# A gated cross-attention block: rsqrt iterations, LayerNorm products and weight halves change engines during the first six pairs

## The diff under test

For the first six pairs the Newton steps run on VectorE, in three instructions each, where GpSimd took four, and the norm and the halves of q and k follow at once; both LayerNorm products of these pairs go to GpSimd. The low halves of the six later weight pieces are made by GpSimd, under a semaphore of their own. For all pairs k's high half is made by VectorE between the norm and q's high half, where ScalarE made it. After the first six pairs VectorE does the first LayerNorm product ahead of the sum of squares, where it came after the guess.

```diff
 # TensorE and SyncE wait for w_rest where they waited for w_lo (pieces 2 to 7)
 # ScalarE
-            def k_high(s):
-                act.wait_ge(S["norm_done"], s.done())
-                wait(act, S["kT_done"], s.done(1, 32))
-                for a in range(2):
-                    last = nc.scalar.activation(kz_rows(0, a), k32(a), ACT.Copy)
-                last.then_inc(S["hi_k"], 1)
...
-                if filling(s.back(1)):
-                    run(k_high, s.back(1))
                 run(exps, s.back(2), 1)
-                if not filling(s.back(1)):
-                    run(k_high, s.back(1))
 # VectorE
+            def newton(s, n):
+                dve.wait_ge(S["seeded"] if n == 0 else S["newton"], s.done() if n == 0 else s.part(n, NEWTON))
+                v.tensor_tensor(nt[:, :], half_ms[:, :], rqk[:, :], ALU.mult).then_inc(S["nt1"], 1)
+                dve.wait_ge(S["nt1"], s.part(n + 1, NEWTON))
+                v.tensor_tensor(nt[:, :], nt[:, :], rqk[:, :], ALU.mult).then_inc(S["nt2"], 1)
+                dve.wait_ge(S["nt2"], s.part(n + 1, NEWTON))
+                v.scalar_tensor_tensor(out=rqk[:, :], in0=nt[:, :], scalar=-1.5, in1=rqk[:, :],
+                                       op0=ALU.add, op1=ALU.mult).then_inc(S["newton"], 1)
+            def k_high(s):
+                dve.wait_ge(S["norm_done"], s.done())
+                wait(dve, S["kT_done"], s.done(1, 32))
+                for a in range(2):
+                    last = v.tensor_copy(kz_rows(0, a), k32(a))
+                last.then_inc(S["hi_k"], 1)
+            def norm_and_halves(s):
+                run(qk_norm, s)
+                run(k_high, s)
+                run(q_high, s)
+                run(q_low, s)
             def emit(s):
                 if not is_first(s):
                     run(first_stats, s)
                     run(first_mean, s)
+                    if not filling(s):
+                        run(first_norm, s)
                 run(sums_of_squares, s.back(1))
                 run(half_means, s.back(1))
                 run(guess, s.back(1))
-                if not is_first(s):
-                    run(first_norm, s)
+                if filling(s.back(1)):
+                    for n in range(NEWTON):
+                        run(newton, s.back(1), n)
+                    norm_and_halves(s.back(1))
                 run(y_lo, s.back(4))
...
                 ffn_event(s.back(2), 2)
-                run(qk_norm, s.back(1))
-                run(q_high, s.back(1))
-                run(q_low, s.back(1))
+                if not filling(s.back(1)):
+                    norm_and_halves(s.back(1))
                 ffn_event(s.back(2), 3)
-                run(second_norm, s.back(3))
+                if not filling(s.back(3)):
+                    run(second_norm, s.back(3))
                 ffn_event(s.back(2), 4)
                 ffn_event(s.back(2), 5)
-                split_more(s)
 # GpSimd
+            def split_weights(i):
+                pool.wait_ge(S["w_hi"], i + 1)
+                g.tensor_tensor(pieces[i][2], staged(i), pieces[i][1].bitcast(F32), ALU.subtract).then_inc(S["w_rest"], 1)
...
                 run(rstd, s, ve1, rstd1, "1")
-                run(newton, s.back(1), 0)
-                run(newton, s.back(1), 1)
-                run(newton, s.back(1), 2)
+                if filling(s):
+                    run(first_norm, s)
+                if filling(s.back(1)):
+                    run(k_low, s.back(1))
+                else:
+                    for n in range(NEWTON):
+                        run(newton, s.back(1), n)
                 h_rest(s.back(2), 1)
                 run(variance, s.back(3), mv2, ve2, "2")
                 run(rstd, s.back(3), ve2, rstd2, "2")
-                run(k_low, s.back(1))
+                if filling(s.back(3)):
+                    run(second_norm, s.back(3))
+                if not filling(s.back(1)):
+                    run(k_low, s.back(1))
                 h_rest(s.back(2), 3)
                 h_rest(s.back(2), 5)
+                for i in split_in_slot(s):
+                    split_weights(i)
```

More of the change, by code:

```diff
@@ L218, in flamingo_block @@
         names = """x_in0 x_in1 x_in2 x_in3 c_in0 c_in1 c_in2 c_in3 w_in0 w_in1 gate_in out_stored
-            zeroed kz_zeroed ident_made const_made w_hi w_lo tanh_g gate_half
+            zeroed kz_zeroed ident_made const_made w_hi w_lo w_rest tanh_g gate_half
             bn1 mv1_done ve1_done rstd1_done xn_done tr_done tT_hi_done tT_lo_done qk_done v_done
@@ L249, in split_in_slot, with split_before @@
             return [QKV_PIECES + 2 * s.q - 2, QKV_PIECES + 2 * s.q - 1]
+        def split_before(eng, i):
+            eng.wait_ge(S["w_lo"], min(i, QKV_PIECES))
+            if i > QKV_PIECES:
+                eng.wait_ge(S["w_rest"], i - QKV_PIECES)
         block = stack.enter_context(nc.Block())
@@ L257, in load_weights @@
                 if i >= 2:
-                    sp.wait_ge(S["w_lo"], i - 1)
+                    split_before(sp, i - 1)
                 dst = staged(i)
@@ L413, in ffn_piece @@
                         if not s.looped:
-                            pe.wait_ge(S["w_lo"], len(pieces))
+                            pe.wait_ge(S["w_rest"], len(pieces) - QKV_PIECES)
                     if j >= 3 and part == 0:
@@ L431, in ffn_piece @@
                     if not s.looped:
-                        pe.wait_ge(S["w_lo"], UP_PIECES)
+                        pe.wait_ge(S["w_rest"], UP_PIECES - QKV_PIECES)
                         pe.wait_ge(S["norm_done"], FILL_PAIRS)
@@ L584, in _ @@
             act.wait_ge(S["zeroed"], 2)
-            act.wait_ge(S["kz_zeroed"], 1)
             slots(act, emit)
@@ L598, in split_weights @@
                 v.tensor_tensor(pieces[i][2], staged(i), pieces[i][1].bitcast(F32), ALU.subtract).then_inc(S["w_lo"], 1)
-            def split_more(s):
-                for i in split_in_slot(s):
-                    split_weights(i)
             def first_stats(s):
@@ L752, in emit @@
                 ffn_event(s.back(2), 2)
-                run(qk_norm, s.back(1))
-                run(q_high, s.back(1))
-                run(q_low, s.back(1))
+                if not filling(s.back(1)):
+                    norm_and_halves(s.back(1))
                 ffn_event(s.back(2), 3)
-                run(second_norm, s.back(3))
+                if not filling(s.back(3)):
+                    run(second_norm, s.back(3))
                 ffn_event(s.back(2), 4)
                 ffn_event(s.back(2), 5)
-                split_more(s)
             run(first_stats, FIRST)
             run(first_mean, FIRST)
-            run(first_norm, FIRST)
             for i in range(QKV_PIECES):
@@ L768, in _ @@
             zero_and_halve_gate()
+            dve.wait_ge(S["kz_zeroed"], 1)
             slots(dve, emit)
@@ L804, in newton, with first_norm, second_norm @@
                                 ALU.subtract).then_inc(S["nt3"], 1)
-                pool.wait_ge(S["nt3"], s.part(n + 1, NEWTON))
+                pool.wait_ge(S["nt3"], s.part(n + 1 - NEWTON * FILL_PAIRS, NEWTON))
                 g.tensor_tensor(rqk[:, :], rqk[:, :], nt[:, :], ALU.mult).then_inc(S["newton"], 1)
+            def split_weights(i):
+                pool.wait_ge(S["w_hi"], i + 1)
+                g.tensor_tensor(pieces[i][2], staged(i), pieces[i][1].bitcast(F32), ALU.subtract).then_inc(S["w_rest"], 1)
+            def first_norm(s):
+                pool.wait_ge(S["rstd1_done"], s.done())
+                g.tensor_scalar(xn[:, s.ring(2), :], xbuf[:, s.q, :], mv1[:, 0:1], rstd1[:, 0:1],
+                                ALU.subtract, ALU.mult).then_inc(S["xn_done"], 1)
+            def second_norm(s):
+                pool.wait_ge(S["rstd2_done"], s.done())
+                g.tensor_scalar(yn[:, s.ring(2), :], xr[:, s.ring(8), :], mv2[:, 0:1], rstd2[:, 0:1],
+                                ALU.subtract, ALU.mult).then_inc(S["yn_done"], 1)
             def k_low(s):
```

## The computation

```python
def _rmsnorm(t):                       # over the 8 elements of a head
    return t * jax.lax.rsqrt(jnp.mean(t * t, axis=-1, keepdims=True) + 1e-6)
# x, ctx: (64, 64, 256) float32; 32 heads of 8
q, k, v = _layernorm(x) @ Wq.T, ctx @ Wk.T, ctx @ Wv.T      # split into heads
attn = softmax(_rmsnorm(q) @ _rmsnorm(k).T * 8 ** -0.5) @ v
x = x + tanh(g_xattn[0]) * attn
y = _layernorm(x)
x = x + tanh(g_ffn[0]) * ((silu(y @ w_gate.T) * (y @ w_up.T)) @ w_down.T)   # hidden 1024
```

## Baseline

| | |
|---|---|
| median of 3 runs (lowest to highest) | 522.25 us (521.64 to 523.34) |
| the profiled execution: time, span | 524.45 us, 522.1 us |
| busy: TensorE, VectorE, ScalarE, GpSimd | 472.0, 338.7, 271.7, 304.6 us |
| mean granted TensorE clock | 0.95 of full |
| TensorE busy in 20 to 30, 60 to 70, 80 to 100 us | 2.96, 4.86, 16.81 us |

### One profiled run, no edit

How to read it: one execution, slowest core, us unless ns; L and a number is a source line. 1 busy time by engine, 2 the same in 40 slices (tenths; PEclk the granted TensorE clock), 3 DMA queues, 4 the chain that set the end, 5 groups by cost and what they waited for, 6 DMA issues and landing times.

```text
span 522.1 us, 14538 instructions
## 1 busy us (share of the span) xinstructions
PE 472.0 (90%) x5504; PEld 402.9 (77%) x5504; DVE 338.7 (65%) x783; ACT 271.7 (52%) x586; POOL 304.6 (58%) x649
## 2 busy tenths in 40 slices
PE   3376567999999999999999999999999999979997
PEld 3365556877987898788978888878988798759887
DVE  5657755777577766677577857777587757634341
ACT  3456455566456645665466635665366546522340
POOL 1555755677466764778467745776567746612240
PEclk9657877999999999999999999999999999979999
DMA  7267544356453344544364444355464545220101
GB/s 221 42 158 167 100 84 83 68 76 83 83 101 74 71 85 103 83 82 81 64 121 82 73 80 99 59 82 83 82 114 71 82 82 93 41 33 1 40 0 41
DMA packets 117131, 42.58 MB, mean 82 GB/s; under 512 B 102992, under 2 KB 116304, under 8 KB 117072
## 3 DMA queue, kind: packets, MB, share of 16 engines
q1 hardware_dynamic: 112800, 37.50, 40.2%
q10 hardware_dynamic: 4272, 4.20, 2.4%
HBM read 12.32 MB, written 4.19 MB: 32 GB/s over the span
## 4 chain that ended last, share of the span: by engine, by line
PE 63%; DMA 9%; DVE 9%; SPq 6%; issue 5%; ACT 4%; POOL 3%; POOLq 0%; DVEq 0%; ACTq 0%
PE bank L315 18%; PE bank L317 16%; PE bank L316 16%; DMA kT<-kz 9%; PE bank L383 5%; PE bank L368 4%; SPq L282 4%; SPq L274 3%; DVE qk L643 2%; ACT hb L533 1%; PE bank L401 1%; DVE q L658 1%; PE bank L393 1%; DVE wup_lo L598 1%; PE bank L325 1%
## 5 line engine op out<-in xcount | busy, mean ns | idle before, releaser
L821 POOL TENSOR_TENSOR h_lo<-hb,h_hi 128x512 fp32r<-128x512 f32 x64 | 82.4, 1287 | 67.8 <-ACT h_hi L537 67.8
L315 PE MATMUL bank<-yT_hi,wup_hi 128*128 128x512 f32 x256 | 106.4, 416 | 0.0
L317 PE MATMUL bank<-yT_hi,wup_lo 128*128 128x512 f32 x256 | 102.4, 400 | 0.0
L316 PE MATMUL bank<-yT_lo,wup_hi 128*128 128x512 f32 x256 | 102.3, 400 | 0.0
L483 ACT ACTIVATE p<-bank 128x512 f32<-128x512 f32 x128 | 69.3, 596 | 30.8 <-PE bank L368 29.8
L315 PE MATMUL bank<-wdn_hi,h_hi 128*128 128x256 f32 x256 | 74.2, 290 | 0.1
L714 DVE SCALAR_TENSOR_TENSOR hb<-hb,bank 128x512 f32<-128x512 f32 x64 | 44.0, 687 | 46.4 <-ACT hb L533 46.1
L317 PE MATMUL bank<-wdn_hi,h_lo 128*128 128x256 f32 x256 | 71.9, 281 | 0.0
L316 PE MATMUL bank<-wdn_lo,h_hi 128*128 128x256 f32 x256 | 71.8, 280 | 0.0
L812 POOL TENSOR_TENSOR kz<-qk,kz 128x256 f16<-128x256 f32 x64 | 47.4, 760 | 41.6 <-ACT kz L516 41.6
L315 PE MATMUL bank<-wqkv_hi,tT_hi 128*128 128x256 f32 x192 | 62.0, 323 | 5.7 <-DVE tT_lo L621 4.3
(11 more groups left out here) (69 smaller groups left out, 982.7 us busy)
## 6 DMA issues: line engine op xcount, KB each, us to landing
xbuf<-x SPq DMA_DIRECT2D x32, 128.0 KB, 2.1
cbuf<-ctx_in SPq DMA_DIRECT2D x32, 128.0 KB, 2.2
out<-obuf ACTq DMA_DIRECT2D x7, 512.0 KB, 2.9
stage<-w_up SPq DMA_DIRECT2D x4, 512.0 KB, 4.7
kT<-kz SPq DMA_TRANSPOSE x64, 4.4
stage<-w_down SPq DMA_DIRECT2D x2, 512.0 KB, 4.9
stage<-w_qkv SPq DMA_DIRECT2D x2, 384.0 KB, 3.9
qT<-q SPq DMA_TRANSPOSE x32, 3.3
```

Source lines behind the costliest of these rows:

```text
L315: mm(o, lh, rh, start=first, stop=False)
L316: mm(o, lh, rl, start=False, stop=False)
L317: return mm(o, ll, rh, start=False, stop=last)
L821: g.tensor_tensor(h_lo[:, c, :], hb[:, c % 3, :], h_hi[:, c, :].bitcast(F32), ALU.subtract).then_inc(S["h_lo_done"], 1)
```

## Measured

The kernel now needs 4.0% more time.

| | before | after |
|---|---|---|
| median (lowest to highest) | 522.8 us (521.64 to 523.38, 4 runs) | 543.72 us (542.42 to 544.44, 4 runs) |
| ratio to before, 95% interval | | 1.040 (1.037 to 1.043) |
| span of the profiled execution | 522.1 us | 542.6 us |
| first feed-forward matmul at | 87.29 us | 95.19 us |
| from there to the end of the span | 434.8 us | 447.4 us |

The change made the kernel slower by about 21 us. Of the 20.5 us between the two spans 7.9 lie in the fill, ahead of the first feed-forward matmul, and 12.6 behind it. A span is that of one execution: the one profiled after the change took 544.44 us, the longest of its four.

A forecast was written before the change was run, and what follows sets the result against it. A chain through the pairs bounds the fill; the first three pairs save about 1.8 us each, later ones nothing to 0.5, together 5 us, steady state zero: 517.5 us, between 511.5 and 522.5.

The forecast's parts named there:

- In the steady state I count zero.: Steady pairs after the fill: Newton starting about 1 us later set against an earlier k, net zero.
- TensorE busy 98.06 of 100 us: After the fill: TensorE nearly always busy, so fill savings reach the end; steady state gives back at most a few us.
- Newton at 2.3 us instead of 4.74.: Newton in the fill: nine VectorE instructions instead of twelve, about 0.25 us each, 2.3 us, or 2.4 less.
- the sum of 10.3 us per pair: Fill, new chain per pair from reduce and seed through Newton, norm, k, q, tT_lo and projection to squares: 10.3 us.
- Later slots of the fill at 11.6 us.: Fill pairs once normalize and residual come in between: 11.6 us each; pairs after the first three save nothing to 0.5.
- The weights leave VectorE.: Early fill: 2.36 us of weight halves on VectorE, which hold up the next pair's statistics, go away.
- The rival, 530 us.: Rstd wait and k's high half delay VectorE's feed-forward products, GpSimd's halves the norm: no fill gain, 8 us lost; slower 0.16.

## Review

### Why the prediction was wrong

The prediction was 517.5 us, between 511.5 and 522.5, and the kernel took 543.72. The main cause is k's high half on VectorE: with it alone put back on ScalarE the kernel took 530.12 us, so 13.6 of the 21 us came back, and behind the first feed-forward matmul, where 12.6 us had been lost, the span was as long as before the change (434.8 us).

- **"In the steady state I count zero."** This step failed, and it was the dearest. It set an earlier k against a later Newton, and neither counted. k's low half ended no earlier (3.25 us after the norm's start against 3.12), since ScalarE had mostly started k's high half 0.8 us after the norm already and had not queued. A later Newton cost nothing: with the first LayerNorm product put back behind the guess the kernel took 543.97 us. What the sum left out is that SyncE's queue issues q's flip (its transposing DMA) ahead of k's, and that k's high half now delays q's halves: by 0.4 us because it stands ahead of them on VectorE, and by 0.35 because k's low half on GpSimd now starts 0.29 us ahead of q's, which then takes 1.04 us instead of 0.69. k's flip came 0.64 us later per pair (4.11 us after the norm against 3.47), and TensorE's waits for the transposed k rose from 4.6 to 16.0 us. As an estimate, 0.64 us times the 24 pairs or so behind the fill is 15 us, near the 12.6 lost. TensorE busy 98.06 of 100 us was read as room for a few us of harm; it also meant that nothing was left to take up a delay.
- **Newton at 2.3 us instead of 4.74.** Right: 2.57 us from the first instruction to the norm. In slots 1 and 2 the sum of 10.3 us per pair held too (10.58 and 10.68 us).
- **Later slots of the fill at 11.6 us.** This failed: from the sum of squares of slot 3 on, the slots took 13.58, 16.64, 13.59 and 13.56 us (before: 12.24, 9.20, 12.96 and 9.96). The sum had the time of normalize and residual in it, but of what stands behind Newton and the norm on VectorE it asked only for tT_lo who waits. The low half of yT (the transposed input of the feed-forward part) and the residual have waiters too. The first held up the scores, 9.9 us in three slots, and through them q's flip; the second held up a load that SyncE's queue has ahead of the flips. With only the first moved ahead of Newton the kernel took 543.15 us, as the second wait took over; with both moved, and k on ScalarE, it took 526.56 us and the first feed-forward matmul came 2.35 us earlier than with k on ScalarE alone.
- **The weights leave VectorE.** The sum took their 2.36 us per slot out and put nothing in for GpSimd. This failed. VectorE had time to spare there: after the change it waits 3.16 and 3.15 us for squares in slots 2 and 3. On GpSimd the halves took 4.70 us per slot instead of 2.36, held up three small VectorE instructions by 1.9, 0.8 and 2.1 us, and delayed the LayerNorm product behind them. With them back on VectorE, and k on ScalarE, TensorE's waits for that product up to 102 us fell from 18.3 us to 12.0, the first feed-forward matmul came at 87.32 us, where it was before the change (87.29), and the kernel took 526.22 us. There the product was still GpSimd's, at 1.22 to 1.30 us instead of 0.41; its own move was not measured alone, and no loss in the fill was left that it would have to explain.
- **The rival, 530 us.** It named k's high half on VectorE and GpSimd's halves, the right two, at a chance of 0.16, but sent the first through VectorE's feed-forward products, while it acted through q's halves and the flips, and it was too small.

How far the two causes in the fill add up, and what share of the steady loss is q's longer low half rather than its later start, was not measured by runs of its own; the second is read from rows alone. Among the kernels with k on VectorE the stretch behind the first feed-forward matmul also differed, from 447.4 to 452.6 us; where it was longer, TensorE's waits for the transposed k up to 470 us were 18.6 to 19.3 us, not 16.0. Why is open.

### What to carry to other kernels

When work moves to an engine that is in order, list everything behind it in that engine's program and ask for each who waits for it; here the harm came from q's halves, yT and the residual, none of which the change was about. Follow each product to the queue that ships it: k could not leave before q, so an earlier k that delays q is a later k. A shorter instruction count on an engine with idle time is no saving, and the engine that takes the work over needs to be asked both for its own duration and for whom it holds up meanwhile.

### What the runs showed of the hardware

A GpSimd instruction with two inputs kept out some VectorE instructions until it ended: half the mean square (half_ms) and the guess of the reciprocal root (tensor_scalar and its like, 0.20 us alone) took 2.08 and 2.27 us against pieces of 2.34 us, and no more than 0.57 us against pieces of 0.46 us. A sum of squares (tensor_reduce) that started in the same stretch took its usual 0.69 us. Of two subtractions, q's on VectorE and k's pair on GpSimd, the order of the starts set the times. Apart from each other they took 0.69 and 1.30 us; with VectorE's starting 0.33 us ahead, 0.69 and 1.52; with GpSimd's starting 0.29 us ahead, 1.04 and 1.87. The Trainium skill, page "SBUF — State Buffer", section "Who interferes with whom", says that the two engines share one pair of ports which one of them holds for a whole instruction, that tensor_scalar in its faster modes and instructions with two SBUF inputs can ask for it, and that tensor_reduce never does; these rows agree with it.

GpSimd was slower than VectorE by different factors: 2.36 us against 1.22 for the subtraction of 128x1024, but 1.22 to 1.30 against 0.41 for the LayerNorm product of 128x256. The page "GPSIMD Engine Reference", section "Engine selection", of the Trainium skill has about two times for two inputs, which agrees, and roughly the full rate for one input, which the LayerNorm product here does not reach; the measurement decides.
